# Last graph aggregation with a 512-column operand, and a third layer whose PSUM banks follow without padding

**Trace summary.** One profiled execution on the slowest core, in us unless ns is written; L12 is line 12 of the kernel. 1 busy time (PEld: TensorE's weight loads), 2 busy tenths in 40 slices (PEclk: granted clock), 3 DMA queues, 4 the chain that ended last, 5 costly groups with the idle time before them and its releaser, 6 DMA issues.

```text
span 254.9 us, 4023 instructions; the slowest of 8 cores (252.2 to 254.9 us)
## 1 busy us (share of the span) xinstructions
PE 244.6 (96%) x1562; PEld 222.1 (87%) x1562; DVE 160.9 (63%) x419; ACT 82.1 (32%) x172; POOL 29.9 (12%) x38
## 2 busy tenths in 40 slices
PE   8999999999999999959999999999999999899993
PEld 7689999878999988838999999978889888799992
DVE  2649878889998899796761697985045211233344
ACT  4669313347224311334531050112056123220000
POOL 0000000000000000312442200527400000000220
PEclk9998899999999999997999999999999999999999
DMA  6999999700032000000000000000000000000112
GB/s 141 300 242 369 297 310 342 243 17 3 1 82 68 18 3 0 0 0 0 3 1 3 0 0 3 0 3 0 0 0 3 0 0 3 0 3 0 44 42 82
DMA packets 9555, 16.71 MB, mean 66 GB/s; under 512 B 960, under 2 KB 4416, under 8 KB 9536
## 3 DMA queue, kind: packets, MB, share of 16 engines
q1 hardware_dynamic: 9536, 16.46, 21.2%
HBM read 15.41 MB, written 1.05 MB: 65 GB/s over the span
## 4 chain that ended last, share of the span: by engine, by line
PE 66%; DVE 15%; DMA 7%; SPq 5%; ACT 3%; issue 2%; DVEq 0%; ACTq 0%
PE banks L456 56%; DMA xres<-x_dram 7%; SPq L417 3%; PE banks L601 3%; PE banks L600 3%; PE banks L679 3%; DVE stats L998 2%; DVE slab L966 2%; DVE P_lo L944 1%; DVE Q_lo L946 1%; DVE xres L1030 1%; DVE stage L1100 1%; PE banks L654 1%; DVE W_hi L1210 1%; DVE stage L1259 1%
## 5 line engine op out<-in xcount | busy, mean ns | idle before, releaser
L456 PE MATMUL banks<-A_hi,slab 128*128 128x512 f32 x128 | 39.9, 391 | 0.1
L456 PEld LDWEIGHTS banks<-A_hi,slab 128*128 128x128 f32 x128 | 24.0, 188 | 5.4 <-DVE slab L944 0.3
L456 PE MATMUL banks<-A_lo,slab 128*128 128x512 f32 x64 | 24.9, 389 | 0.0
L771 ACT ACTIVATE std<-mv,eps 128x2 f32<-128x2 f32 (+2 forms) x24 | 7.1, 296 | 53.7 <-DVE mv L1008 53.7
L456 PE MATMUL banks<-slab,A_hi 128*128 128x256 f32 x128 | 23.1, 283 | 0.0
L1421 POOL TENSOR_SCALAR stage<-stage,negm,rstd 128x512 f32<-128x512 f32 x8 | 7.6, 953 | 121.8 <-DVE rstd L1023 121.8
L1421 POOL TENSOR_SCALAR xres<-ytmp,negm,rstd 128x256 f32<-128x256 f32 x14 | 10.7, 774 | 86.1 <-DVE rstd L1023 86.1
L944 DVE TENSOR_TENSOR slab<-ytmp,slab 128x512 fp32r<-128x512 f32 x8 | 5.5, 693 | 23.2 <-ACT slab L926 23.2
L456 PEld LDWEIGHTS banks<-slab,A_hi 128*128 128x128 f32 x128 | 20.0, 192 | 0.0
L513 PE MATMUL banks<-P_hi,A_hi 128*128 128x258 f32 x64 | 18.9, 295 | 0.0
L515 PE MATMUL banks<-P_hi,A_lo 128*128 128x258 f32 x64 | 18.8, 294 | 0.0
(11 more groups left out here) (157 smaller groups left out, 661.5 us busy)
## 6 DMA issues: line engine op xcount, KB each, us to landing
A_raw<-adjT_dram SPq DMA_DIRECT2D x16, 256.0 KB, 10.4
slab_raw<-adj_dram SPq DMA_DIRECT2D x8, 512.0 KB, 17.1
W_raw<-weights_dram SPq DMA_DIRECT2D x10, 256.0 KB, 13.7
xres<-x_dram SPq DMA_DIRECT2D x1, 1024.0 KB, 19.0
xT_raw<-xT_dram SPq DMA_DIRECT2D x3, 256.0 KB, 5.5
out_dram<-xres SPq DMA_DIRECT2D x3, 256.0 KB, 2.6
rows_sb<-rows_dram SPq DMA_DIRECT2D x1, 640.0 KB, 12.9
ytmp<-diag_dram SPq DMA_DIRECT2D x1, 512.0 KB, 13.5
```

Of the source, the lines that this page charges most:

```text
L456: mm = nc.tensor.matmul(o, s, v, start=(start and i == 0), stop=(stop and i == len(passes) - 1), skip_group_check=True)
L771: nc.scalar.activation(std[:, i:i + len(norm[1])], v, ACT.Sqrt, bias=eps[:]).then_inc(std_ready.sem, std_ready.one(norm))
```

**Old kernel.**

| | us |
|---|---|
| time, median of 3 (254.90 to 255.01) | 254.99 |
| profiled execution, its own time | 256.77 |
| its span, slowest of 8 cores (252.2 to 254.9) | 254.9 |
| TensorE busy in the span, 1562 matmuls | 244.6 (96%) |
| VectorE busy | 160.9 (63%) |
| ScalarE busy | 82.1 (32%) |
| GpSimd busy | 29.9 (12%) |
| TensorE in 227.1 to 244.4 us, granted clock 1.00 | 17.3 of 17.3 |

**Task.**

```python
def _gcn_layer(x, adj, W, b):
    support = jnp.einsum('bnf,fh->bnh', x, W)
    return jnp.einsum('bnm,bmh->bnh', adj, support) + b
x1 = relu(_gcn_layer(x, adj, W1, b1))
x2 = relu(_gcn_layer(x1, adj, W2, b2))
out = _layernorm(x + _gcn_layer(x2, adj, W3, b3), axis=-1)
```

**Patch.** In the last aggregation each of the tiles 0 to 5 gets a bank of its own. Its hi stationary tile is now multiplied by `S_hi` and `S_lo` in one matmul of 512 columns (two pieces of 256, 8 KB apart in the slab), which leaves two half sums side by side in the bank; the lo stationary tile is multiplied by `S_hi` into the first half as before. So a step over m has two matmuls and two weight loads in place of three. VectorE adds the half sums of a pair of tiles in two dependent additions of 512 columns, which read two neighbouring banks, in place of two independent ones of 256. Tiles 6 and 7 keep the three matmuls. The bank order no longer skips the six places ahead of A3: A3 takes banks 2 to 5, L3 6, 7, 0, 1, 2, 3, 4, 5.

```diff
@@ job_labels
-    taken += [None] * (-len(taken) % 8)
     job(*(("A3", g) for g in PAIRS))
-    job(*(("L3", g) for g in PAIRS[:-1]), *(("L3 tile", t) for t in LAST))
+    job(*(("L3 tile", t) for t in range(NT)))
@@ build
+        def both_halves(m):
+
+            return slab[:, 2 * NT * F:4 * NT * F].rearrange("p (k c) -> p k c", k=2)[:, :, F * m:F * (m + 1)]
@@ tensor
-            for label, tiles in [(("L3", g), (2 * g, 2 * g + 1)) for g in PAIRS[:-1]] + [(("L3 tile", t), (t,)) for t in LAST]:
+            for t in range(NT):
+                label = ("L3 tile", t)
                 open_bank(label)
-                for i, t in enumerate(tiles):
-                    for m in range(NT):
-                        if t == 0 and m % 2 == 0:
-                            pe.wait_ge(split_ready.sem, split_ready.at(("A3", m // 2)))
-                        a = N * m + P * t
-                        product(psum(label)[:, F * i:F * (i + 1)], (A_hi[:, a:a + P], A_lo[:, a:a + P]), nm(S_hi, S_lo, m), m == 0, m == NT - 1,
-                                (bank_done, label) if t == tiles[-1] and m == NT - 1 else None)
+                for m in range(NT):
+                    if t == 0 and m % 2 == 0:
+                        pe.wait_ge(split_ready.sem, split_ready.at(("A3", m // 2)))
+                    a = N * m + P * t
+                    if t in LAST:
+                        product(psum(label)[:, 0:F], (A_hi[:, a:a + P], A_lo[:, a:a + P]), nm(S_hi, S_lo, m), m == 0, m == NT - 1,
+                                (bank_done, label) if m == NT - 1 else None)
+                    else:
+                        nc.tensor.matmul(split_tiles(psum(label)), A_hi[:, a:a + P], both_halves(m), start=m == 0, stop=False, skip_group_check=True)
+                        mm = nc.tensor.matmul(psum(label)[:, 0:F], A_lo[:, a:a + P], tiles_of(S_hi, m), start=False, stop=m == NT - 1, skip_group_check=True)
+                        if m == NT - 1:
+                            mm.then_inc(bank_done.sem, bank_done.one(label))
@@ vector, x4_sum
-                for i, t in enumerate(norm[1]):
-                    nc.vector.tensor_tensor(tile_(ytmp, t % 4), psum(label)[:, F * i:F * (i + 1)], tile_(xres, t), ALU.add).then_inc(last_read.sem, last_read.one(("L3", t)))
-                dve.wait_ge(last_read.sem, last_read.at(("L3", norm[1][-1])))
+                t = norm[1][0]
+                if t in LAST:
+                    nc.vector.tensor_tensor(tile_(ytmp, t % 4), psum(label)[:, 0:F], tile_(xres, t), ALU.add).then_inc(last_read.sem, last_read.one(("L3", t)))
+                else:
+                    y = split_tiles(ytmp[:, F * (t % 4):F * (t % 4 + 2)])
+                    i = place["L3 tile", t]
+                    halves = banks[:, HALF * i:HALF * (i + 2)].rearrange("p (t c) -> p t c", t=2)
+                    link(nc.vector.tensor_tensor(y, halves[:, :, 0:F], split_tiles(xres[:, F * t:F * (t + 2)]), ALU.add))
+                    nc.vector.tensor_tensor(y, halves[:, :, F:HALF], y, ALU.add).then_inc(last_read.sem, last_read.one(("L3", t)))
+                dve.wait_ge(last_read.sem, last_read.at(("L3", t)))
                 statistics(norm, [tile_(ytmp, t % 4) for t in norm[1]])
                 invert(norm)
 
             for g in PAIRS[:-1]:
-                x4_sum(("L3", g), ("x4", (2 * g, 2 * g + 1)))
+                x4_sum(("L3 tile", 2 * g + 1), ("x4", (2 * g, 2 * g + 1)))
```

More of the change, by code:

```diff
@@ L254, in build @@
         psum_read = Signal(sem("psum_read"), read_labels())
-        last_read = Signal(sem("last_read"), [("L3", t) for t in range(NT)])
+        last_read = Signal(sem("last_read"), [("L3", t) for t in (*range(0, NT - 2, 2), *LAST)])
         xw_copied = Signal(sem("xw_copied"), PAIRS)
@@ L304, in reader @@
                 return psum_read, (kind, 2 * g + 1)
-            if kind == "L3":
-                return last_read, (kind, 2 * g + 1)
             if kind == "beta":
```

**Outcome.** Change in run time: -0.5%.

| | before | changed |
|---|---|---|
| time, median (20 runs each), us | 255.47 (254.76 to 257.07) | 253.99 (253.18 to 258.42) |
| ratio, 95% interval | | 0.995 (0.9931 to 0.9969) |
| profiled execution, its own time, us | 256.77 | 253.4 |
| spans of the eight cores, us | 252.2 to 254.9 | 249.9 to 251.6 |
| matmuls in the slowest core | 1562 | 1514 |

By the ratio, the change makes the kernel 0.5% faster, about 1.3 us (interval 0.8 to 1.8).

The account below looks back on a forecast made before the run. TensorE was taken to bound the kernel where the change acts, from 222.90 us to the last product. 254.99 - 0.97 (wait) - 0.64 (width) = 253.4 us, range 253.0 to 253.9.

Parts of the forecast that it names:

- The wait: Second product of the third support stage (A3): new bank order removes TensorE's 0.97 us wait for a split, nothing replacing it.
- The width: Aggregation tiles 0 to 5: a step over m falls from 0.36 to 0.347 us, saving about 0.64 us over 48 steps.
- its danger: Aggregation: 512-column matmuls from pieces 8 KB apart, alternating with 256-column ones, take 0.27 us; time 255.5 us; slower given 0.02.
- the sums of a pair: VectorE's last sums: two dependent 0.69 us additions delay the chain some 0.7 us, tile 6 about 0.25 us, not the end.

**Why the prediction was right in direction and mechanism, and missed the time.**

The main cause of the measured gain is the bank order. With the padding of that order alone taken out, the stretch from the first matmul of the third support product to the last addition out of PSUM fell from 30.03 to 28.99 us; with the wide operand alone it fell to 29.71; with both to 28.67. So 1.04 of the 1.36 us are the wait for a bank, 0.32 the width.

- The wait. The prediction said that the second product of the third support stage waited only for the reader of its bank, that 0.97 us would go, and that nothing would take its place. This held. The measured part is 1.04 us, since TensorE also restarted slowly after the wait: 0.19 us to the next start instead of 0.12.
- The width. The prediction took 0.227 us for a 512-column matmul from a stage where all have 512 columns and 0.12 for one of 256 from a stage where all have 256, and added them: 0.347 us per step, 0.64 us over 48 steps. This is the step that failed, a mis-sized term. Side by side the two take 0.3533 us, and the gain is 0.32. With all matmuls of the step 512 wide each took 0.227 us again; with the operand in one piece (and so the wrong columns multiplied) the step stayed at 0.3533. So it is the mixing of the widths and not the reach of 8 KB. The prediction had named both together as its danger, at 0.27 us for the wide matmul, and set it aside because a gathered operand in the rows showed no loss. For the reach that was right. The mixing those rows could not show, as they come from the middle of a 512-column stream; where such a stream begins behind 256-column matmuls, at 198.71 us of the kernel before, the first five take 0.232 us each.
- The Trainium skill, "TensorE: Matmul & The Clock Gate", section "Back-to-back issue gap", gives N/2.4 + 2.5 ns as the gap of an isolated matmul of N columns at the full clock; worked out from it, an estimate, that is 216 and 109 ns. The traces here do not agree: at a granted clock of 1.00 they show 227 and 120 ns in streams of one width, and 353 ns for one of each. The measurement decides.
- VectorE. The prediction let the sums of a pair take 0.7 us longer and tile 6 start 0.25 us late, without effect on the end. Its own figures, twice 0.69 less 0.76, give 0.62 and about 0.16 us. Measured: 0.69 us for each addition, tile 6 0.15 us late, 0.58 us of idle time again ahead of tile 7. So the step held, with two figures rounded too high.
- The sum. Forecast 1.61 us of gain; the timelines show 1.36, and the times a ratio of 0.995 (0.9931 to 0.9969), about 1.3 us of 255.47. That interval, 0.8 to 1.8 us, holds both 1.61 and 1.36; only the timelines tell them apart.
- The level. The forecast of 253.4 us started from 254.99, the median of three runs; over 20 runs the kernel before had 255.47, between 254.76 and 257.07, and the changed one 253.99, just above the upper bound of 253.9. With the right size of the width term the same start would have given 253.63, inside the range; with the later median the forecast gain would have given 253.86, inside too. The miss took both. That the level floats could be read beforehand: the profiled execution itself had taken 256.77 us. The float comes from parts that the change does not touch: the eight cores began the third support stage between 217.85 and 220.58 us in the profiled execution before and between 216.87 and 218.46 us in the one after, while the stretch behind it agreed within 0.01 us, and the slowest core sets the time. In 6.3 to 25 us all eight cores of that execution had a clock of 0.91 or 0.92, in the one profiled after seven had 1.00 and one 0.91; in 60 to 120 us some cores of each have 0.97 and others 1.00. The range of 0.9 us was too narrow for a maximum over such draws.

The mean over the eight cores is blurred less than the slowest core. Averaged over all cores and the runs that were compared, the spans were 252.30 us before, 251.26 with the bank order alone (1.04 less), 251.79 with the width alone (0.51 less) and, in a series of its own, 250.92 with both (1.38 less), beside 1.04, 0.32 and 1.36 on the timelines. Each difference has a standard error of about 0.1 us.

**What to carry to other kernels.**

When an engine waits although its operands are ready, look up whose reader frees the place it writes to: an order of PSUM banks that is padded to a round number can tie a job to the latest reader, and here taking the padding out cost nothing. Take the price of a matmul from a stream with the same mix of widths as the planned one; prices from the middle of two uniform streams did not add here, and the first matmuls behind a change of width, which the trace of the kernel before holds, would have warned of it. And when a gain of half a per cent is judged by the slowest of eight cores, measure it between two marks around the changed code, where it repeated within 0.01 us over the eight cores while whole runs of one kernel differed by 2 us.

**What the runs showed of the hardware that was not expected.**

- A 512-column matmul and a 256-column one in turn take 0.3533 us, 6.7 ns more than 0.2267 + 0.12 from streams of one width. In twos the two take 0.348 us (5.57 us over 16 steps), in groups of eight 0.349. Behind 256-column matmuls the first five 512-column ones start 233, 236, 228, 233 and 231 ns apart, then 227; behind 512-column ones the first two of 256 start 114 and 119 ns apart, then 120.
- The reach of a moving operand in two pieces 8 KB apart cost nothing that could be seen against 512 columns in a row (28.67 us both).
- After 0.81 us of idle time at a granted clock of 1.00 the first start-to-start distance was 0.19 us instead of 0.12.
